# Graph by graph in the last attention, and output products split in two passes, in a graph network kernel

## The edit

In the last attention layer (L == 1) the two halves become the two graphs: eight units with all heads of graph 0, then eight of graph 1 (`block_of`). The output products of both layers go to the banks LOW (bank 0, which held the scores, and bank 1, one of the two of the turns) in place of HIGH (banks 2 and 3), and are split: in the first attention layer by features (feature half 0 after the first half of heads, feature half 1 after the second), in the last one by graphs (all of graph 0, with its rows, once its low part is there; then graph 1's high products after its high part and its low products after its low part). Because they use the score bank, the first of them wait for the last scores (`s_min`). The product with W0 near the start is split in high and low in the same way, and its bias rows are added between them. All queues have a new merge; GpSimd now makes its three weight sums in one piece between thread 0's and thread 1's first roots. Readers of the output banks take LOW for HIGH. The number of products is the same.

```diff
     tensor=
...
-        v1*2 t1*4 s1*1 s0*1 t0*4 s1*1 v1*4 t1*4 s0*1 s1*1 v0*4 t0*4 s1*1 v1*2 t1*2 s1*1 t1*2 t0*4 s1*1 t1*2 v0*4 t0*2
-        t1*4 s1*1 v1*4 0*16 s1*1 t1*4 0*2 t1*4 0*3 t1*2 v1*4 1*21 0*26 1*26 v0*1 v1*1""",
...
+        t0*2 t1*2 s1*1 v0*2 t0*2 v0*2 s1*1 t1*2 0*13 s1*1 t1*4 0*5 s1*1 0*3 v1*4 t1*6 v1*4 t1*2 1*21 0*26 1*26 v0*1
+        v1*1""",
...
     vector=
...
-        t1*7 s1*1 s0*1 t0*4 s1*2 t0*7 s1*1 t1*3 v1*7 v0*1 t1*4 v0*7 s1*1 v0*1 s1*1 t1*11 v1*1 0*33 v1*7 0*1 v1*1 0*3
-        1*22 0*1 1*14 0*4 1*6 0*1 1*1 0*4 1*4 t0*1 t1*1""",
...
+        v0*7 v1*7 t1*4 v0*1 s1*1 v1*1 0*22 s1*1 t1*4 0*11 t1*7 0*3 v1*7 0*1 v1*1 0*1 1*36 0*4 1*6 0*1 1*1 0*4 1*4 t0*1
+        t1*1""",
...
-    gpsimd="""w*1 0*25 w*1 1*24 w*2 1*1 0*44 1*44 0*48 1*48 0*67 1*72 0*57 1*60 0*68 1*60 0*1 1*1 0*7 1*7""",
-    sync="""w*1 0*85 1*85 0*48 1*48 0*85 1*85 0*57 1*97 0*41 1*1 0*1 1*1""")
+    gpsimd="""w*1 0*25 w*3 1*25 0*44 1*44 0*48 1*48 0*67 1*72 0*65 1*60 0*49 1*48 0*12 1*13 0*7 1*7""",
+    sync="""w*1 0*85 1*85 0*48 1*48 0*84 1*75 0*1 1*10 0*57 1*97 0*41 1*1 0*1 1*1""")
...
@@ -239,14 +241,20 @@
                 return divmod(k, LAYER_SLOTS)
             return None, None
+        def block_of(L, group, block):
+
+            return (block, group) if L == 0 else (2 * group + block % 2, block // 2)
+
         def unit(u):
-            half, place = divmod(u, GROUP)
-            return place // 2, half, place % 2
-
-        def heads_of(half, pair):
-
-            return [QUAD * half + 2 * pair + j for j in range(2)]
+            L, n = divmod(u, UNITS)
+            group, place = divmod(n, GROUP)
+            r, quad = block_of(L, group, place // 2)
+            return r, quad, place % 2, group, place // 2
+
+        def heads_of(quad, pair):
+
+            return [QUAD * quad + 2 * pair + j for j in range(2)]
         def turn(v):
@@ -279,25 +287,46 @@
                 last = by_feature_lo(bank, m, act[1], t, k, stop and k == KT - 1, more)
             return last
-        def by_node(bank, m, act, j, opened=False):
+        def by_node(bank, m, act, j):
             wh, wl = w(m)
             for i in range(2):
                 c = slice((2 * j + i) * P, (2 * j + i + 1) * P)
                 for k in range(KT):
                     last = mm3(bank[j][:, i * D:(i + 1) * D], (act[0][:, k, c], act[1][:, k, c]),
-                               (wh[:, k, :], wl[:, k, :]), k == 0 and not opened, k == KT - 1, opened)
+                               (wh[:, k, :], wl[:, k, :]), k == 0, k == KT - 1)
             return last
-        def open_rows(bank, j, row, x=None):
+        def by_node_hi(bank, m, hi, j, k, start=False):
             for i in range(2):
-                o = bank[j][:, i * D:(i + 1) * D]
+                c = slice((2 * j + i) * P, (2 * j + i + 1) * P)
                 for n in range(2):
-                    nc.tensor.matmul(o, mean_of[:, :], row_parts[:, row, n, :], start=i == 0 and n == 0, stop=False, skip_group_check=True)
-                if x is not None:
-                    for part in x:
-                        nc.tensor.matmul(o, ident_ws[:, :], part[:, 2 * j + i, :], start=False, stop=False, skip_group_check=True)
+                    last = nc.tensor.matmul(bank[j][:, i * D:(i + 1) * D], hi[:, k, c], w(m)[n][:, k, :],
+                                            start=start and i == 0 and n == 0, stop=False, skip_group_check=True)
+            return last
+
+        def by_node_lo(bank, m, lo, j, k, stop):
+
+            for i in range(2):
+                c = slice((2 * j + i) * P, (2 * j + i + 1) * P)
+                last = nc.tensor.matmul(bank[j][:, i * D:(i + 1) * D], lo[:, k, c], w(m)[0][:, k, :],
+                                        start=False, stop=stop, skip_group_check=True)
+            return last
+
+        def add_rows(bank, j, row, start):
+
+            for i in range(2):
+                for n in range(2):
+                    nc.tensor.matmul(bank[j][:, i * D:(i + 1) * D], mean_of[:, :], row_parts[:, row, n, :],
+                                     start=start and i == 0 and n == 0, stop=False, skip_group_check=True)
+
+        def open_with_x(bank, j, x):
+
+            for i in range(2):
+                for n, part in enumerate(x):
+                    nc.tensor.matmul(bank[j][:, i * D:(i + 1) * D], ident_ws[:, :], part[:, 2 * j + i, :],
+                                     start=i == 0 and n == 0, stop=False, skip_group_check=True)
         def adj_product(T, t, b, hi, lo):
@@ -344,15 +373,29 @@
                 if part == 0:
                     pe.wait_ge(consts_ready, 3)
-                    pe.wait_ge(rows_lo, 1)
                 pe.wait_ge(T.S["xn_lo"], part + 1)
-                open_rows(T.Y, part, 0, (T.xn_hi, T.xn_lo))
-            if k in (4, 5) and part == 0:
-
-                if k == 4:
+                open_with_x(T.Y, part, (T.xn_hi, T.xn_lo))
+            if k == 4 and part == 2:
+
+                pe.wait_ge(rows_lo, 1)
+                for j in range(2):
+                    add_rows(T.Y, j, 0, False)
+            if k == 4 and part < 2:
+
+                if part == 0:
                     weights(pe, "w0")
-                    pe.wait_ge(T.S["af_lo"], 2)
-                by_node(T.Y, "w0", (T.af_hi, T.af_lo), k - 4, opened=True).then_inc(T.S["fill_y"], 1)
+                for j in range(2):
+                    if j == 0:
+                        pe.wait_ge(T.S["af_hi"], part + 1)
+                    by_node_hi(T.Y, "w0", T.af_hi, j, part)
+            if k == 5 and part < 2:
+
+                for j in range(2):
+                    if j == 0:
+                        pe.wait_ge(T.S["af_lo"], part + 1)
+                    last = by_node_lo(T.Y, "w0", T.af_lo, j, part, part == KT - 1)
+                    if part == KT - 1:
+                        last.then_inc(T.S["fill_y"], 1)
             if k == 9 and part < KT:
                 if part == 0:
@@ -448,9 +491,6 @@
                 to_features(T.LOW, (T.x2, T.x3)[L], part).then_inc(T.S["xf_fill"], 1)
             if c in (3, 5) and part == 0:
-                if c == 3:
-                    if L > 0:
-                        pe.wait_ge(T.S["res_b"], 2 * L)
                 for j in range(KT):
                     if c == 3:
                         pe.wait_ge(T.S["xf_hi"], 2 * L + j + 1)
@@ -470,17 +510,46 @@
                 if c == 7:
                     pe.wait_ge(T.S["q_lo"], 2 * L + 2)
                 by_node(T.HIGH, wv_, XF, c - 7).then_inc(T.S["v_fill"], 1)
-            if c == OUT0 + 2 and L == 1 and part < 2:
+            if c == OUT0 + 1 and part < 2:
                 if part == 0:
-                    pe.wait_ge(rows_lo, 2)
-                    pe.wait_ge(T.S["on"], 2 * QUADS)
-                open_rows(T.HIGH, part, 1)
+                    pe.wait_ge(T.S["s_min"], 2 * UNITS * (L + 1))
+                    pe.wait_ge(T.S["of_lo"], 2 * L + 1)
+                    if L == 1:
+                        pe.wait_ge(rows_lo, 2)
+                else:
+                    v = TURNS * L + TURNS - 2
+                    by_act = v % TURNS in ACT_TURNS
+                    pe.wait_ge(T.S["pt_act" if by_act else "pt_dve"], turned(v + 1, by_act))
+                if L == 0:
+                    by_node_hi(T.LOW, wo_, T.q_hi, part, 0, start=True)
+                    by_node_lo(T.LOW, wo_, T.q_lo, part, 0, False)
+                else:
+                    add_rows(T.LOW, part, 1, True)
+                if L == 1 and part == 0:
+                    for t in range(KT):
+                        by_node_hi(T.LOW, wo_, T.q_hi, 0, t)
+                        last = by_node_lo(T.LOW, wo_, T.q_lo, 0, t, t == KT - 1)
+                    last.then_inc(T.S["o_fill"], 1)
+            if c == OUT0 + 2 and part < 2:
+
+                if part == 0:
+                    pe.wait_ge(T.S["of_hi"], 2 * L + 2)
+                if L == 0:
+                    by_node_hi(T.LOW, wo_, T.q_hi, part, 1)
+                else:
+                    by_node_hi(T.LOW, wo_, T.q_hi, 1, part)
             if c in (OUT0 + 3, OUT0 + 4) and part == 0:
-                if c == OUT0 + 3:
+                j = c - OUT0 - 3
+                if j == 0:
                     pe.wait_ge(T.S["of_lo"], 2 * L + 2)
-                by_node(T.HIGH, wo_, OF, c - OUT0 - 3, opened=L == 1).then_inc(T.S["o_fill"], 1)
+                if L == 0:
+                    by_node_lo(T.LOW, wo_, T.q_lo, j, 1, True).then_inc(T.S["o_fill"], 1)
+                else:
+                    last = by_node_lo(T.LOW, wo_, T.q_lo, 1, j, j == KT - 1)
+                    if j == KT - 1:
+                        last.then_inc(T.S["o_fill"], 1)
         def pe_scores(pe, T, u):
@@ -489,11 +558,11 @@
                 pe.wait_ge(T.S["stack1"], (L + 1) * 6 * 16)
             else:
                 pe.wait_ge(T.S["s_min"], 2 * u)
-            if n == GROUP:
+            if n == (GROUP, GROUP // 2)[L]:
                 pe.wait_ge(T.S["stack2"], (L + 1) * 6 * 16)
```

(81 more changed lines are left out.)

## The program it belongs to

```python
x = ln(x + (adj @ x) @ W0 + b0)
h = x                                   # 3 gated steps
for _ in range(3):
    a = adj @ h; av = concat(a, a)
    z = sigmoid(lin(av, w3) + lin(h, u3)); r = sigmoid(lin(av, w4) + lin(h, u3))
    h = (1 - z) * h + z * tanh(lin(av, w5) + lin(r * h, u5))
x = ln(x + h)
q, k, v = x @ Wq + bq, x @ Wk + bk, x @ Wv + bv      # 8 heads of 32, 256 x 256 scores a graph
x = ln(x + softmax(q k^T / sqrt(32) + (1 - adj) * -1e9) v @ Wo + bo)
q, k, v = x @ w_qkv                                   # 8 heads again
o = softmax(where(adj == 0, -inf, q k^T / sqrt(32))) v @ w_proj + b_proj
x = ln(x + o + ln(o) * gamma + beta)
```

## Baseline

| | us |
|---|---|
| median of 3 runs | 264.65 (263.51 to 264.97) |
| the profiled execution's own time | 263.82 |
| its span, slowest of 8 cores | 262.0 (259.9 to 262.0) |

### Its profile

The page is one execution under the profiler, slowest core; times in us unless marked ns, Lnnn a source line. Parts: engine busy times, 40 slices in busy tenths (PEclk is TensorE's granted clock), DMA queues, the critical chain, the costliest instruction groups (busy, mean ns, idle before and its releaser), DMA issues. The chain is left out here.

```text
span 262.0 us, 6051 instructions; the slowest of 8 cores (259.9 to 262.0 us)
## 1 busy us (share of the span) xinstructions
PE 239.1 (91%) x2196; PEld 160.8 (61%) x2196; DVE 206.2 (79%) x584; ACT 173.9 (66%) x462; POOL 49.9 (19%) x70
## 2 busy tenths in 40 slices
PE   6599999999999999999999999998999999999700
PEld 6488646446465544645566876986576687788500
DVE  0469786948555567785999999999799899997994
ACT  2347376767753566346489999994469999998310
POOL 1004714030120213123152000002027000001342
PEclk9689999999999999999999999999999999999985
DMA  5898000040212004000333300000142310000004
GB/s 116 255 324 303 29 1 0 20 64 20 60 23 60 0 14 69 0 1 3 125 117 120 124 4 3 3 1 4 63 160 78 126 61 4 3 3 4 0 0 160
DMA packets 18381, 16.51 MB, mean 63 GB/s; under 512 B 9904, under 2 KB 16176, under 8 KB 18224
## 3 DMA queue, kind: packets, MB, share of 16 engines
q1 hardware_dynamic: 18352, 16.14, 21.1%
HBM read 6.69 MB, written 1.05 MB: 30 GB/s over the span
## 5 line engine op out<-in xcount | busy, mean ns | idle before, releaser
L670 ACT ACTIVATE p_sb<-sp,s_min 128x256 f32<-128x256 f32 x128 | 63.4, 500 | 1.4 <-DVE s_min L918 1.3
L918 DVE CUSTOM_DVE_ANT_0 sp<-bank,neg_mask 128x256 f32<-128x256 f32 x128 | 47.4, 418 | 3.5 <-issue 2.5
L527 PE MATMUL bank<-ident,p_sb 128*128 128x128 f32 x256 | 34.8, 275 | 0.4 <-DVE pt L944 0.2
L527 PEld LDWEIGHTS bank<-ident,p_sb 128*128 128x128 f32 x256 | 28.8, 140 | 3.1 <-issue 1.2
L944 DVE COPY pt<-bank 128x512 f32<-128x512 f32 x40 | 26.5, 683 | 1.6 <-PE bank L527 1.3
L999 POOL TENSOR_TENSOR keep<-tz,hF 128x512 f32<-128x512 f32 x12 | 15.5, 1315 | 63.1 <-ACT tz L615 63.1
L266 PE MATMUL bank<-af_hi,W_hi 128*128 128x512 f16 x72 | 27.3, 379 | 0.0
L267 PE MATMUL bank<-af_hi,W_lo 128*128 128x512 f16 x72 | 27.3, 379 | 0.0
L670 ACT ACTIVATION_READ_ACCUMULATOR p_sb<-sp,s_min 128x1 f32 x128 | 24.6, 192 | 0.0
L497 PE MATMUL bank<-ks,qs 96*128 96x256 f16 x128 | 23.6, 274 | 1.0 <-DVE s_min L918 0.6
L259 PE MATMUL bank<-W_hi,xn_hi 128*128 128x256 f16 x64 | 18.6, 291 | 4.0 <-DVE W_lo L1139 4.0
(11 more groups left out here) (150 smaller groups left out, 555.7 us busy)
## 6 DMA issues: line engine op xcount, KB each, us to landing
raw_b<-in_weights SPq DMA_DIRECT2D x1, 2304.0 KB, 17.5
qs<-q_hi SPq DMA_DIRECT2D x16, 128.0 KB, 2.3
ks<-k_hi SPq DMA_DIRECT2D x16, 128.0 KB, 2.3
raw_a<-in_weights SPq DMA_DIRECT2D x3, 512.0 KB, 9.3
rows<-in_x SPq DMA_DIRECT2D x4, 256.0 KB, 7.9
raw_a<-in_weights SPq DMA_DIRECT2D x4, 256.0 KB, 7.6
qs<-q_lo SPq DMA_DIRECT2D x8, 128.0 KB, 2.4
ks<-k_lo SPq DMA_DIRECT2D x8, 128.0 KB, 2.3
```

The costliest lines, as they stand in the source:

```text
L527: last = nc.tensor.transpose(bank[:, i * P:(i + 1) * P], T.p_sb[:, u % 3, j, m * P:(m + 1) * P], ident[:, :])
L670: nc.scalar.activation(T.p_sb[:, u % 3, j, :], T.sp[:, u % 3, j, :], ACT.Exp, bias=T.s_min[:, u % 3, j:j + 1], scale=-1.0, accum_out=T.sum ...
L918: V.tensor_tensor_reduce(out=T.sp[:, u % 3, j, :], in0=T.SC[:, j * N:(j + 1) * N], in1=neg_mask[:, L, r % KT, :], scale=1.0 / (WS * WS), s ...
```

## Forecast, written ahead of the run

TensorE was taken to bound the kernel nearly everywhere, with VectorE setting the end behind the last attention. Closing the last bank sooner gave the only counted term, -2.4 us of 264.65: 262.2 us, range 258.8 to 266.2.

## On the chip

Change in run time: +0.65%.

The changed kernel takes 266.06 us (median of 16 runs) beside 263.84 us for the kernel before on the same chips: a ratio of 1.0065, 95% interval 1.0044 to 1.0086. It is slower by about 1.7 us; the forecast was 262.2 us, 2.4 us faster. In some executions of several kernels (4 of the 16 here) pairs of cores ran at a mean granted clock of about 0.93 or less in place of 0.96 to 0.98, so ratios are taken without those executions (median of the other 12 here: 265.71 us) and core means without those cores, and where hardly an execution was free of them the mean span of the remaining cores is given in place of a time. A mean span is not the metric: the metric follows the slowest core.

What follows compares the result with a forecast made beforehand.

Steps and rivals of the forecast that it cites:

- The sum: Whole kernel: -2.4 us, of 264.65, giving 262.2 us.
- one engine there, GpSimd: At the start: GpSimd does all weight sums, 1.27 us each; having waited 21.9 us in all, three more should fit.
- the rival: All streams, attention saturated: new merges place instructions too early and stall PE; 5 us of gaps give 267.2 us; slower 0.15.
- starts as much sooner: Tail, VectorE: the last bank's residual, at 250.03 us, starts as much sooner as that bank closes, 2.4 us.
- only four products would stand behind thread 1's last low part: Tail, TensorE: four low products of 24 are left behind that low part, 4/24 of 2.9 us, about 0.5 us.
- the last bank would close 2.4 us sooner: Tail, TensorE: the last output bank closes near 246.3 us in place of 248.74, 2.4 us sooner.
- The prediction's own row: Profile row cited for 245 to 255 us: PE busy 3.39 us, VectorE 9.25, so VectorE sets the end.
- the low part's own time, 245.81 us: End of the last attention: thread 1's last low part is written at 245.13 + 0.68 = 245.81 us.
- The VectorE chain behind takes about as long: Tail: from last residual to last normalisation's start stays about 6.6 us, both residuals still ahead of graph 0's products with gamma.
- Some tenths more from thread 0's finer products, some back from the grouping: Last attention and tail: finer output products of thread 0 may give some tenths; its new grouping may cost some.

## Review

### Why the prediction was wrong

**Main cause of the slowdown: the start.** The kernel before with only the changed graph part (split W0 product and the new merge up to the first attention) takes 265.46 us, ratio 1.0071, as much as the whole change (1.0065); the changed kernel with only that part put back has a mean core span of 260.51 us, beside 260.80 us before (not clearly different) and 262.04 us with the change. TensorE has no idle time between 15 and 35 us in the kernel before (median of the cores) and 2.2 us in the changed one; the last gated state is written at 125.3 us in place of 123.6. From 35 to 150 us TensorE idles about 1 us in either kernel, so nothing makes it up. One gap comes from ScalarE's queue: the preparation of weight u3 waits up to 2.75 us for its transfer, and thread 1's input split, whose data are there, is behind it. With that split moved ahead the idle time falls to 1.1 us and the cores' mean span from 262.04 to 261.51 us; the slowest core did not gain (266.68 us in the only execution that gives a time). With thread 0's first normalisation also put back into its old order on VectorE the mean span is 261.30 us (before: 260.8 to 260.9), a further step within the noise, and the idle time stays at 1.2 us. A third wait, 0.7 to 1.1 us ahead of the first gated step, was seen and not removed, and whether the split W0 product or the merge makes the waits was not separated.

**The step that failed for the start.** The sum had no term for the start. The prediction looked at one engine there, GpSimd, and found it harmless. That was right: thread 1's first root came 1.30 us after GpSimd had fallen idle on the slowest core, for want of statistics. It did not read the ScalarE and VectorE orders of the same stretch, although they are in the diff, and put the new merge's gaps only into the rival (5 us of gaps, 267.2 us). That rival was the true mechanism at less than half its size (2.2 us of idle time), and TensorE's being full was the reason to give it more weight.

**The step that failed at the end: the last residual "starts as much sooner".** The prediction said that only four products would stand behind thread 1's last low part, that the last bank would close 2.4 us sooner, and that the last residual on VectorE would start as much sooner. The first is so: from low part to last product it is 0.8 us in place of 2.9 us. The last is not. In the kernel before, VectorE is busy with thread 0's last stage and thread 1's other residual without a gap over 0.2 us, and the last residual starts 1.3 us after the last product has ended: it waits for its own queue, not for the bank. The new attention code under the old merge shows it: the last product ends 1.4 us behind the low part in place of 2.9, and the last residual (4.9 us after the low part has started) and the last normalisation (12.9 us after its end) do not move at all. The prediction's own row said as much: VectorE was busy 9.25 us of the 10 from 245 to 255. What makes the stretch shorter in the changed kernel, 10.5 us in place of 12.9, is the split together with VectorE's new order, which does one graph's product with gamma, sum and statistics of thread 0 ahead of thread 1's low part. VectorE's new order without the split was not tried; by an estimate from these traces (2.9 us for the products, 0.9 us for the squares of the bank behind them) the last residual would have started 3.8 us behind the end of the low part, where it is 4.2 us before and 1.7 us after. So both are needed, and that the size, 2.5 us, is near the forecast's 2.4 is luck.

**The time of the low part, taken as fixed.** The sum took the low part's own time, 245.81 us, as fixed. It is not. The chain from thread 1's last scores to its last low part takes 8.6 us before and after (medians 235.5 to 244.0 us and 239.0 to 247.6 us). In the kernel before, thread 0's 24 output products, 2.6 us of TensorE, ran inside that chain, where TensorE would have waited. In the changed one 22 of them stand ahead of thread 1's last scores, and thread 1's own products take their place. With the start put back, the last scores come 2.1 us later than before (237.6 against 235.5), the last product at 247.1 against 247.0 us, the last normalisation ends at 256.8 against 257.0 us, and the cores' mean span is 260.51 against 260.80 us. So 2.5 us are gained behind the low part, and a later last score unit takes nearly all of them back; TensorE idles 1.1 us less from 240 to 250 us and 1.3 us more from 150 to 240.

How much of the later scores is owed to thread 0's products (22 x 0.11 = 2.4 us of work ahead of them) and how much to the idle time that the new attention merge adds is argued from the traces, not shown. Moving thread 1's last scores ahead by hand made the low part 2.4 us later still, since its scaling then waited for thread 0's last stage on VectorE. Whether another order would keep both gains stays open.

**"The VectorE chain behind takes about as long": held.** From the last residual to the last normalisation's start it is 6.6 us before and after. "Some tenths more from thread 0's finer products, some back from the grouping": the grouping is not free. Under the old merge the new attention code makes 269.94 us (ratio 1.0214), in part because the second stack of keys is wanted after four score units in place of eight and had not landed (one wait of 2.0 us). The new merge hides that.

### What to carry to other kernels

When one engine is full from end to end, taking work from behind the last dependency moves the end only if that work fills time in which the engine waited; ask what filled that wait before and where it goes. Follow the chain back to its first link (here the last score unit), not to its last, and ask of the reader behind the product what it waited for: here VectorE's own queue, so that closing the bank sooner moved nothing until that queue was reordered too. And when a change brings a new order for all queues, read the first 40 us of every queue: an instruction that waits for a transfer, put ahead of one whose data are ready, can stall the full engine, and here no slack behind it gave the time back.

### What the runs showed of the hardware that was not expected

TensorE's rate at the start differs from core to core in one execution. In the kernel before, core 7 idled 4.02 us and then ran its products with adj at 0.21 us start to start, the granted clock being 0.76 over 10 to 20 us; after 1.33 us idle on core 7 of the changed kernel they ran at 0.11 us and the clock stayed 1.00. The two rates are the 1.2 and 2.4 GHz levels. The Trainium skill, "TensorE: Matmul & The Clock Gate", section "Part 1: The HAM clock gate", says that the default state is the throttled one and that activity releases it; these two cores agree with that. The idle time just ahead does not settle it: core 5 of the kernel before ran the same products at 0.21 us after only 1.11 us idle, and there the profile gives a granted clock of 1.00 from 5 to 15 us, so the spacing of the products tells more than that column. Core 7 had full rate from its first products in the changed kernel, and still ended 1.4 us later (263.4 against 262.0 us).
